# TensorE's order within a pair: the router part of z, then y around the router's small products, then the rest of z

### What is the reference?

```python
x = x + attn_ref(cond_ref(x, cond, ...), bv_q, bv_k, bv_v)
x = x + ffn_ref(conv_ref(x, cond, conv_w, c_w, fside), A_w, B_w, Wq_w, keys)

# cond_ref: per batch element a mixed 64x64 matrix:     y = agg_w @ x + agg_b
# attn_ref: Q = y*q_bind, K = y*k_bind, V = y*v_bind per head; sigmoid(scores*4*scale), causal; attn @ V
# conv_ref: grouped convolution (4 groups, 9 taps) over the channels
def ffn_ref(x, A_w, B_w, Wq_w, keys):
    q = einsum('bsd,rd->bsr', x, Wq_w)              # 16 router columns
    scores = einsum('bsr,er->bse', q, keys)         # 64 experts
    top_vals, top_idx = top_k(scores, 16)
    gate = sum(one_hot(top_idx) * softmax(top_vals))
    z = einsum('bsd,nd->bsn', x, A_w)               # 512 columns, 8 for each expert
    return einsum('bsn,on->bso', z * gate, B_w) * 2.0
```

### What was edited?

z_product is split into its two parts. Part 1 of z comes first, then the first half of y, the router's transpose, the second half of y, the router's score product, and then part 0 of z. Where a step has no new pair a, or no pair f, the order stays: the router's products are then between the matmuls of part 0 of z. Number and size of the matmuls do not change, nor do the programs of the other engines.

```diff
-            def z_product(pair):
-                n = number(pair)
-                wait(pe, chi_rdy, n + 1)
-                for part in (1, 0):
...
-                        if part == 0 and q == ROUTER_AT[0]:
-                            wait(pe, q_rdy, n + 1)
-                            wait(pe, zlo_rdy, n)
-                            nc.tensor.transpose(ps_t[0:RD, 0:P], q_sb[:], ident[:]).then_inc(q_mm, 1)
-                        if part == 0 and q == ROUTER_AT[1]:
-                            wait(pe, qT_rdy, n + 1)
-                            nc.tensor.matmul(ps_t[:, P:P + E], qT_sb[:], pp[:, cp["keys_t"]],
-                                             start=True, stop=True).then_inc(rs_mm, 1)
+            def query_turn(pair):
+                n = number(pair)
+                wait(pe, q_rdy, n + 1)
+                wait(pe, zlo_rdy, n)
+                nc.tensor.transpose(ps_t[0:RD, 0:P], q_sb[:], ident[:]).then_inc(q_mm, 1)
+
+            def route_product(pair):
+                n = number(pair)
+                wait(pe, qT_rdy, n + 1)
+                nc.tensor.matmul(ps_t[:, P:P + E], qT_sb[:], pp[:, cp["keys_t"]],
+                                 start=True, stop=True).then_inc(rs_mm, 1)
+
+            def z_product(pair, part, routed):
+                n = number(pair)
+                if part == 1:
+                    wait(pe, chi_rdy, n + 1)
...
+                    if not routed and part == 0 and q == ROUTER_AT[0]:
+                        query_turn(pair)
+                    if not routed and part == 0 and q == ROUTER_AT[1]:
+                        route_product(pair)
...
             def step(a, c, f):
-                if a is not None and not is_second(a):
-                    y_product(a)
+                routed = a is not None and f is not None
                 if is_first(f):
                     pe.wait_ge(a_lo_rdy, PIECES)
                 if f is not None:
-                    z_product(f)
+                    z_product(f, 1, routed)
+                if a is not None and not is_second(a):
+                    y_product(a, 0)
+                    if routed:
+                        query_turn(f)
+                    y_product(a, 1)
+                    if routed:
+                        route_product(f)
+                if f is not None:
+                    z_product(f, 0, routed)
```

More of the change, by code:

```diff
@@ L886, in _, with y_product @@
             nc.tensor.transpose(ps_t[0:2 * H, P:2 * P], bqk_t[:, 3, 2, :], ident[:]).then_inc(v_turn, 1)
-            def y_product(pair):
+            def y_product(pair, j):
                 n, par = number(pair), pair[1]
@@ L891, in y_product @@
                 wait(pe, wt_in[par], pair[0] * 32 + 32)
[L892 to L903, removed]
+                if not is_second(pair):
+                    wait(pe, r_rdy, n * 4 - 2 + 2 * j)
+                else:
+                    pe.wait_ge(cond_dve, 9)
+                    pe.wait_ge(cond_act, 4)
+                for k in range(4):
+                    h, half = 2 * j + k // 2, k % 2
+                    last = nc.tensor.matmul(y_banks(pair)[j][:, k * P:(k + 1) * P],
+                                            x_sb[par][:, h, half * P:(half + 1) * P],
+                                            wt_sb[par][:], start=True, stop=True)
+                last.then_inc(y_mm, 1)
             def scores(pair):
@@ new lines, in query_turn @@
+                wait(pe, q_rdy, n + 1)
[10 more added lines that the diff above has]
+                    wait(pe, chi_rdy, n + 1)
+                if is_last(pair):
+                    pe.wait_ge(r_rdy, 4 * PAIRS)
+                else:
+                    wait(pe, o_rdy, n * 2 - part)
+                cols = slice(part * ZW, (part + 1) * ZW)
+                bank = z_banks(pair)[part][:, 0:ZW]
+                for q in range(Q):
+                    nc.tensor.matmul(bank, c_hi[:, q, :], a_hi[:, q, cols], start=(q == 0), stop=False)
+                    nc.tensor.matmul(bank, c_hi[:, q, :], a_lo[:, q, cols], start=False, stop=False)
+                    if not routed and part == 0 and q == ROUTER_AT[0]:
+                        query_turn(pair)
+                    if not routed and part == 0 and q == ROUTER_AT[1]:
+                        route_product(pair)
+                if part == 1:
+                    wait(pe, clo_rdy, n + 1)
+                for q in range(Q):
+                    last = nc.tensor.matmul(bank, c_lo[:, q, :], a_hi[:, q, cols],
+                                            start=False, stop=(q == Q - 1))
+                last.then_inc(z_mm, 1)
@@ L1015, in step @@
                 if is_first(a):
-                    y_product((0, 1))
+                    y_product((0, 1), 0)
+                    y_product((0, 1), 1)
                 if c is not None and not is_first(c):
```

### Where does the old version spend its time?

One profiled execution on the slowest core, in us unless ns is written; L12 is line 12 of the kernel. 1 busy time (PEld: TensorE's weight loads), 2 busy tenths in 40 slices (PEclk: granted clock), 3 DMA queues, 4 the chain that ended last, 5 costly groups with the idle time before them and its releaser, 6 DMA issues.

```text
span 383.1 us, 7420 instructions
## 1 busy us (share of the span) xinstructions
PE 366.7 (96%) x2575; PEld 339.7 (89%) x2575; DVE 224.5 (59%) x591; ACT 90.2 (24%) x178; POOL 115.2 (30%) x89
## 2 busy tenths in 40 slices
PE   6978779999999999999999999999999999999996
PEld 5477779898999999898989999998989999998884
DVE  0467776555674837555665748475656647383542
ACT  4413422213040402222130403022131304030100
POOL 6044033242424041332424240422424241412010
PEclk9999889999999999999999999999999999999999
DMA  7565414151423315141514233241514142312302
GB/s 275 205 174 225 111 32 101 62 127 43 122 39 124 56 68 110 70 115 41 136 26 138 43 100 72 73 112 68 117 41 130 28 141 44 86 25 65 48 29 82
DMA packets 34766, 35.46 MB, mean 93 GB/s; under 512 B 8440, under 2 KB 27040, under 8 KB 34720
## 3 DMA queue, kind: packets, MB, share of 16 engines
q1 hardware_dynamic: 33408, 30.22, 30.2%
q10 hardware_dynamic: 1344, 5.06, 3.6%
HBM read 17.22 MB, written 9.46 MB: 70 GB/s over the span
## 4 chain that ended last, share of the span: by engine, by line
PE 84%; DVE 1%; ACT 0%; issue 0%; DVEq 0%
PE ps_c L945 14%; PE ps_z L963 8%; PE ps_z L995 8%; PE ps_z L1000 8%; PE ps_z L996 8%; PE ps_z L976 8%; PE ps_z L964 8%; PE ps_s L912 7%; PE ps_y L900 6%; PE ps_y L931 5%; PE ps_t L984 2%; PE ps_s L920 2%; PE ps_t L971 1%; PE ps_y L963 1%; PE ps_y L976 1%; PE ps_y L964 1%
## 5 line engine op out<-in xcount | busy, mean ns | idle before, releaser
L451 POOL TENSOR_TENSOR c_lo<-c_sb,c_hi 128x1024 fp32r<-128x1024 f32 x16 | 38.5, 2406 | 157.2 <-ACT c_hi L561 157.2
L963 PE MATMUL ps_z<-a_hi,c_hi 128*128 128x264 f32 x240 | 64.8, 302 | 2.7 <-ACT c_hi L561 2.7
L945 PE MATMUL ps_c<-toep_sb,xg 128*128 128x128 f32 x512 | 62.3, 275 | 0.0
L964 PE MATMUL ps_z<-a_lo,c_hi 128*128 128x264 f32 x240 | 61.2, 285 | 0.0
L945 PEld LDWEIGHTS ps_c<-toep_sb,xg 128*128 128x128 f32 x512 | 59.7, 192 | 0.0
L437 POOL TENSOR_TENSOR kT<-yT,qk 128x512 f32<-128x512 f32 x32 | 32.6, 1040 | 88.8 <-DVE yT L660 88.8
L794 DVE TENSOR_TENSOR o_sb<-ps_z,x_sb 128x512 f32<-128x512 f32 x32 | 22.1, 692 | 62.3 <-PE ps_z L1000 62.3
L995 PE MATMUL ps_z<-b_hi,zt_hi 128*128 128x512 f32 x128 | 51.0, 398 | 0.8 <-ACT zt_hi L554 0.8
L996 PE MATMUL ps_z<-b_lo,zt_hi 128*128 128x512 f32 x128 | 50.2, 392 | 0.0
L963 PEld LDWEIGHTS ps_z<-a_hi,c_hi 128*128 128x128 f32 x240 | 45.8, 191 | 2.9 <-issue 2.8
L964 PEld LDWEIGHTS ps_z<-a_lo,c_hi 128*128 128x128 f32 x240 | 45.9, 191 | 0.0
(11 more groups left out here) (134 smaller groups left out, 554.1 us busy)
## 6 DMA issues: line engine op xcount, KB each, us to landing
xg<-x_sb SPq DMA_DIRECT2D x128, 64.5 KB, 2.5
x_sb<-in_x SPq DMA_DIRECT2D x16, 512.0 KB, 3.5
out<-o_sb SPq DMA_DIRECT2D x32, 256.0 KB, 2.0
raw<-in_a_t ACTq DMA_DIRECT2D x4, 528.0 KB, 9.0
bias_bc<-bias_d SPq DMA_DIRECT2D x16, 128.0 KB, 2.9
raw<-in_b_t ACTq DMA_DIRECT2D x4, 512.0 KB, 7.2
toep_sb<-in_toep ACTq DMA_DIRECT2D x1, 512.0 KB, 10.6
agg_t<-c_sb SPq DMA_DIRECT2D x4, 128.0 KB, 3.7
```

Of the source, the lines that this page charges most:

```text
L451: nc.gpsimd.tensor_tensor(c_lo[:], c_sb[:], c_hi[:].bitcast(F32), ALU.subtract).then_inc(clo_rdy, 1)
L945: last = nc.tensor.matmul(ps_c[j][:, g * P:(g + 1) * P], xg[:, j, g, k:k + M], toep_sb[:, g, k, :], start=(k == 0), stop=(k == 1))
L963: nc.tensor.matmul(bank, c_hi[:, q, :], a_hi[:, q, cols], start=(q == 0), stop=False)
L964: nc.tensor.matmul(bank, c_hi[:, q, :], a_lo[:, q, cols], start=False, stop=False)
```

### What were the times without the change?

| what | value |
|---|---|
| time, median of 3 | 383.51 us (383.45 to 384.12) |
| profiled execution: its own time / its span | 384.97 us / 383.1 us |
| TensorE matmul busy | 366.7 us (96%) |
| VectorE, ScalarE, GpSimd busy | 59%, 24%, 30% |
| share of PE in the chain that ended last | 84% |
| the longest waits of PE | 2.7 us for c_hi, 2.5 us for attnT, 2.3 us for kT, each once |
| yT from y (VectorE), two halves, 200 us into the span | 1.28 us |
| kT from yT (GpSimd), one half | 1.04 us on average |
| granted clock of PE, 47 to 53 us / 55 to 57 us / 200 to 221 us | 1.00 / 0.50 / 1.00 |

### Did it help?

Change in run time: +3.0%.

| kernel | median | ratio to the kernel before (95% interval) |
|---|---|---|
| before | 383.49 us (383.45 to 384.12) | |
| after | 395.26 us (394.24 to 396.29) | 1.0298 (1.0268 to 1.0328) |

The change makes the kernel slower by 3.0%; the forecast was 384.8 us. The spans of the two profiled executions are 383.1 us and 394.3 us, 11.2 us apart.

What follows compares the result with a forecast made beforehand. TensorE was taken as the bound from the first step with a pair f to the end. 383.5 + 1.8 (longer idle there) - 0.5 (transpose) = 384.8 us, range 383.8 to 385.9.

Steps and rivals of the forecast that it cites:

- The new order adds no wait in the steady steps: Steady steps: TensorE has no idle time before, and z first with y ending about 3.2 us later adds none.
- about 1 us of slack: Steady steps: the second kT half, after VectorE's and GpSimd's work on the later y, ends about 1 us before the scores.
- The longer wait for c_hi: First step with a pair f: y waits behind z part 1, so TensorE's idle time grows by 1.78 us to about 4.5.
- The clock's loss stays about the same: After that idle time: the clock already falls to half for some 3.5 us, and about the same loss was expected again.
- The transpose saves 0 to 0.06 us a step: Router's transpose among y's short matmuls: may hide better, 0 to 0.06 us in each of 14 steps, 0 to 0.8 together.

### Why was the prediction wrong?

**The main cause.** GpSimd's x_lo (the low part of x, a subtraction that reads two tensors in SBUF, the on-chip memory) and VectorE's bm (mask times bias, two 64x64 multiplications in the midst of the router's work, both inputs in SBUF) now run at the same time, and the second bm is held until x_lo ends: 2.16 us instead of 0.22 us in each steady step. The router's chain on VectorE ends later, and attnT, the masked attention, stands behind it. TensorE's m, the product that reads attnT, newly waits for it in 13 of 14 steps. With x_lo put ahead of kT on GpSimd, and TensorE's new order kept, the kernel took 386.06 us against 384.32 us of the kernel before (1.0045) instead of 1.0298 times its time. With TensorE's old order and x_lo delayed into the router, it took 393.98 us (1.0229). So the collision makes most of the loss, with either order of TensorE. With x_lo ahead of kT, and y ahead of z in the first step with a pair f, it took 384.55 us (0.9994): those two causes are the whole of the loss as far as the times can tell.

**"The new order adds no wait in the steady steps": wrong, the step that failed.** The forecast followed y through yT and kT to the scores and found about 1 us of slack. That chain does hold: in a steady step kT is ready 1.15 us ahead of the scores, and no steady step waits for it. But it stopped at kT. x_lo stands behind kT (the keys, which GpSimd makes from yT) in GpSimd's order, so a later y also makes x_lo later: by 1.98 us against the scores (from 0.80 us ahead of their start to 1.18 us behind it). At the same time the router's earlier score product brings bm 0.80 us forward. In the kernel before, x_lo ended 0.16 us ahead of the first bm. Those rows were in the trace of before, and they were read for their slack as data, not for what else runs beside them. By these times the later x_lo would reach the first bm even without the earlier router; this is worked out from the rows and was not run, as y's place was not tried without the router's.

The Trainium skill states the rule, on the page "SBUF — State Buffer". Its section "Who interferes with whom" has it that a VectorE instruction with two SBUF inputs contends with a GpSimd instruction that reads SBUF. Its section "SBUF: two separate sides" has it that the one that starts first keeps the shared ports for its whole length and the other "fully blocks". The traces agree: in the changed kernel and in all four experiments each bm, and each not_equal of the router, that began inside an operation of GpSimd ended 0.07 to 0.09 us after it, while max8, tensor_scalar and match_replace kept 0.20 to 0.29 us inside the same operations.

The hold could have been estimated from rows of the kernel before alone. The forecast had kT ready about 1 us ahead of the scores; x_lo, 2.38 us long and next on GpSimd, would then end about 1.4 us behind their start (measured: 1.18 us), while both bm began ahead of it in the kernel before (by 0.64 and 0.25 us). And the trace of before holds one such case, in its first step, where bm fell into kT:

```profile
23.49 2.04 POOL L437 TENSOR_TENSOR kT<-yT,qk 128x512 f32<-128x512 f32 x2 [16.24 <-DVE yT L660]
23.86 1.75 DVE L668 TENSOR_TENSOR bm<-mask_ts,bias_bc 64x64 f32<-64x64 f32 x2
```

These two bm took 0.75 and 0.97 us, and the second ended 0.08 us after kT; the other 30 took 0.21 to 0.23 us each.

**The longer wait for c_hi (the high part of the convolution's result) in the first step with a pair f: right.** TensorE's idle time was forecast to grow from 2.67 by 1.78 us; it is 4.46 us. The first scores of a step with a pair f begin 1.66 us later. With x_lo ahead of kT, putting y first again in that one step took the time from 386.06 to 384.55 us.

**The clock's loss stays about the same: right.** In 54 to 56 us the granted clock was 0.66 before and 0.52 after, in 56 to 60 us 0.74 and 0.81, from 60 us on 1.00 in both (1.00 is the 2.4 GHz level, 0.50 the 1.2 GHz level). Over 54 to 60 us the mean is 0.72 in both: the clock fell earlier and came back earlier.

**The transpose saves 0 to 0.06 us a step among y's matmuls: its lower bound held.** The sum counted 0.5 us for it, and nothing of it came. From the end of the output product to the scores, TensorE takes 7.95 us before (201.72 to 209.67) and 7.96 us after (208.79 to 216.75). Splitting y and moving the two small products costs and gains nothing that shows.

**What stays open.** In one step, the fourth with a pair f, TensorE waits 1.0 us for xg, the convolution's input that comes by DMA. It does so in the changed kernel and with bm moved ahead of yT, and 0.7 us with x_lo ahead of kT and y first in the first step with a pair f; it does not with x_lo ahead of kT alone, nor in the two kernels with TensorE's old order. The row of SyncE's eight xg transfers is 6.0 to 6.9 us long in that step in the four kernels with the new order and 5.5 us in the two with the old one. This is one profiled execution of each, and the cause was not isolated.

### What carries over to other kernels?

When an instruction is moved later, follow not only its consumers but also what stands behind them on the same engines, and ask what will then run beside it. On VectorE and GpSimd, put the GpSimd operations that read SBUF where VectorE waits or reads PSUM, and check each VectorE instruction with two SBUF inputs that falls inside one: here a 0.22 us multiplication hid behind a 0.16 us margin. Look in the trace of the kernel before for instructions that take longer than their equals: the two slow bm at its start were the warning here. And an order that only moves work earlier on a saturated engine, with no wait there to remove, has nothing to gain and every such margin to lose.

### What did the runs show of the hardware that was not expected?

- A held VectorE instruction is recorded as busy, not as idle: bm's row reads 2.16 us for 64x64 elements. VectorE's busy share rose from 59% to 64% with the same work, and no row of idle time or wait points to GpSimd. The sign is a group whose mean has grown with its shape unchanged (260 to 1186 ns).
- Which of the two was held went by which began first. x_lo took 2.37 us beside the held bm, and 2.38 us in the steady steps of the kernel before, where nothing is held. But at the start of the kernel before, where the sum x_sb of VectorE (two SBUF inputs) had begun 0.01 us ahead of it, x_lo took 2.88 us, and the second half of x_sb was held by it in turn (2.85 us; the two halves take 1.29 us together in the steady steps). In the same place of the kernel before with x_lo delayed into the router, x_lo began 0.04 us ahead of x_sb: there it took 2.36 us, and the first half of x_sb 2.87 us. The rows of the first case:

```profile
36.30 3.45 DVE L786 TENSOR_TENSOR x_sb<-r_sb,x_sb 128x512 f32<-128x512 f32 x2
36.31 2.88 POOL L445 TENSOR_TENSOR x_lo<-x_sb,x_hi 128x1024 fp32r<-128x1024 f32 x1 [3.10 <-ACT x_hi L514]
```

- A short wait of TensorE costs more than the wait: m to the turn of z took 0.54 us instead of 0.43 us where m had waited for attnT. In the kernel before, the weight load of m began 0.11 us ahead of m (213.13 and 213.24), beside the convolution; after, both begin at 220.81, since the program waits for attnT ahead of both. That the 0.11 us are this load, no longer hidden, fits the rows but was not tested.
